# A deformable-convolution kernel in which a tap outside the image lends its gather slot to its mirror image

**Profile.** One profiled execution on the slowest core, in us unless ns is written; L12 is line 12 of the kernel. 1 busy time (PEld: TensorE's weight loads), 2 busy tenths in 40 slices (PEclk: granted clock), 3 DMA queues, 4 the chain that ended last, 5 costly groups with the idle time before them and its releaser, 6 DMA issues.

```text
span 2933.2 us, 69824 instructions
## 1 busy us (share of the span) xinstructions
PE 2308.8 (79%) x21314; PEld 1757.2 (60%) x21314; DVE 2023.3 (69%) x3571; ACT 891.6 (30%) x1404; POOL 1685.6 (57%) x1539
## 2 busy tenths in 40 slices
PE   3756597367969896989698969896989698969867
PEld 2433243266657666766676766676667566756746
DVE  6999606644777667766876786678667866696545
ACT  1323004201423332343233324332433243323122
POOL 0000002177767776777677767766777677756772
PEclk9877798677989998999899989998999899989978
DMA  5100120112121212221212221222222212311210
GB/s 113 43 29 29 33 72 0 57 46 49 48 88 46 53 47 91 48 53 45 92 49 51 54 85 46 52 67 65 50 51 81 63 48 52 92 44 41 48 48 18
DMA packets 81316, 160.19 MB, mean 55 GB/s; under 512 B 41663, under 2 KB 46189, under 8 KB 78685
## 3 DMA queue, kind: packets, MB, share of 16 engines
q0 software_dynamic: 49056, 99.65, 13.8%
q1 hardware_dynamic: 22592, 50.90, 4.9%
q10 hardware_dynamic: 9134, 3.81, 0.7%
HBM read 122.80 MB, written 31.46 MB: 53 GB/s over the span
## 4 chain that ended last, share of the span: by engine, by line
PE 56%; DVE 20%; issue 14%; ACT 3%; POOL 3%; POOLq 2%; DMA 1%; DVEq 1%; ACTq 0%; SPq 0%
PE psum L666 15%; PE psum L683 14%; PE psum L560 7%; PE psum L544 5%; PE psum L506 4%; PE psum L647 4%; POOL arena L421 3%; PE psum L531 2%; PE psum L569 2%; PE psum L532 1%; PE psum L525 1%; ACT arena L857 1%; POOLq L433 1%; ACT arena L852 1%; PE psum L636 1%
## 5 line engine op out<-in xcount | busy, mean ns | idle before, releaser
L421 POOL DMA_INDIRECT arena<-corner_table,arena x1519 | 1664.8, 1096 | 719.0 <-issue 569.9
L1342 DVE TENSOR_TENSOR arena<-arena 128x1152 f32<-128x1152 f32 x448 | 582.5, 1354 | 150.6 <-POOLq L406 108.8
L666 PE MATMUL psum<-ident,arena 128*128 128x128 f32 x4608 | 587.0, 283 | 75.8 <-DVE arena L1342 74.4
L683 PE MATMUL psum<-arena 128*128 128x128 f16 x9216 | 545.0, 222 | 61.6 <-issue 53.7
L666 PEld LDWEIGHTS psum<-ident,arena 128*128 128x128 f32 x4608 | 529.0, 147 | 97.8 <-issue 96.9
L683 PEld LDWEIGHTS psum<-arena 128*128 128x128 f16 x9216 | 537.5, 99 | 71.3 <-issue 70.7
L852 ACT ACTIVATE arena<-psum,biasT,w1scale 128x512 f32<-128x512 f32 x512 | 355.3, 781 | 41.5 <-PE psum L544 40.1
L896 ACT ACTIVATE arena<-psum 128x384 f16<-128x384 f32 x192 | 94.1, 490 | 869.9 <-PE psum L636 831.7
L394 POOL MEMSET arena<- 128x16128 f32 x1 | 13.6, 13552 | 477.1 <-DVE scaling L1397 477.1
L560 PE MATMUL psum<-arena,w 128*64 128x512 f32 x1024 | 248.0, 605 | 0.0
L1315 DVE TENSOR_SCALAR arena<-arena,pixel 128x1152 f16<-128x1152 f16 x512 | 225.4, 515 | 3.5 <-ACT arena L896 3.5
(11 more groups left out here) (225 smaller groups left out, 2863.9 us busy)
## 6 DMA issues: line engine op xcount, KB each, us to landing
corner_table<-arena SPq DMA_DIRECT2D x64, 448.0 KB
arena<-corner_table,arena POOLq DMA_INDIRECT x1519
arena<-c_dft SPq DMA_DIRECT2D x16, 1024.0 KB, 4.8
arena<-L_ffn_W ACTq DMA_DIRECT2D x4, 512.0 KB
out_dram<-X SPq DMA_DIRECT2D x8, 256.0 KB
w<-L_ffn_W ACTq DMA_DIRECT2D x2, 512.0 KB
arena<-c_taps SPq DMA_DIRECT2D x1, 392.0 KB
wout<-L_conv_out_w ACTq DMA_DIRECT2D x4, 64.0 KB
```

Source lines behind the costliest of these rows:

```text
L421: pool.indirect_dma_start(out=ring[:, slot, k, :], out_offset=None, in_=table_rows_of[parity], in_offset=bass.IndirectOffsetOnAxis(ap=ista ...
L666: mm = nc.tensor.matmul(P_TA[g // 4][:, g % 4 * P:(g % 4 + 1) * P], prod[:, slot, k, :], ident[:, :], start=(k == 0), stop=(k == K - 1), i ...
L683: mm = nc.tensor.matmul(P_PICK[p][:, k * P:(k + 1) * P], onehot[:, i, p * PCOLS + k * P:p * PCOLS + (k + 1) * P], tab16[:, part, g, i, :], ...
L1342: V.tensor_tensor(prod[:, slot].rearrange("p k (q c) -> p (k q) c", q=4), ring[:, place].rearrange("p k (q c) -> p (k q) c", q=4), weights ...
```

**Old kernel.**

| | before |
|---|---|
| median of three executions | 2940.47 us (2939.86 to 2940.99) |
| profiled execution: its own time, its span | 2935.0 us, 2933.2 us |
| TensorE matmul busy | 2308.8 us (79%) |
| VectorE busy | 2023.3 us (69%), 3571 instructions |
| ScalarE busy | 891.6 us (30%) |
| GpSimd busy | 1685.6 us (57%), 1539 instructions, of them 1519 gathers |
| the chain that ended last, by engine | PE 56%, DVE 20%, issue 14%, ACT 3%, POOL 3%, POOLq 2% |
| mean granted clock of TensorE | 0.905 of full speed |

**Reference program.**

```python
deform = (x @ qd_w + qd_b).reshape(b_, h_, w_, G, K, 2)
scale = (x @ qs_w).reshape(b_, h_, w_, G, K, 1) + dscale
deform = (deform + prior) * jax.nn.sigmoid(scale) * MAX_SCALE
weights = (x @ qw_w + qw_b).reshape(b_, h_, w_, G, K)
# in the sampling: four corners, each with its weight and validity
def gather(yi, xi):
    valid = ((yi >= 0) & (yi < h_) & (xi >= 0) & (xi < w_)).astype(v.dtype)
    yc = jnp.clip(yi, 0, h_ - 1).astype(jnp.int32)
    xc = jnp.clip(xi, 0, w_ - 1).astype(jnp.int32)
    return v[bidx, yc, xc, gidx] * valid[..., None]
return jnp.einsum('bhwgkc,bhwgk->bhwgc', samp, weights)
```

**Patch.** The order of the taps puts horizontal mirror images next to each other: (0, 2), (6, 8) and (3, 5) in the grid's numbering are places 0-1, 2-3 and 4-5. In the five masked groups (`GM = 5`), for each pixel whose first tap of a pair is uncovered (outside the image), that slot takes over the second tap's row index, corner weights and cover, and the second tap's weights and cover become zero there. The sum over the taps is the same. A gather of the second tap is skipped when no pixel of the tile is left that needs it. All the added instructions run on VectorE, at the end of `samples(b)`, once per image; their scratch lies in parts of `D` that are free by then.

```diff
@@ -53,7 +53,8 @@
 KC = 4
 KL = K - KC
 GROUP_ORDER = (2, 0, 1, 3, 4, 5, 6, 7)
-TAP_ORDER = (0, 2, 6, 8, 1, 3, 5, 7, 4)
+TAP_ORDER = (0, 2, 6, 8, 3, 5, 1, 7, 4)
+GM = GD - GA
 LAG = 2
 ORDER = [*range(GP - 1), *range(GP, 4), GP - 1, *range(4, G)]
 PLACE = [ORDER.index(g) for g in range(G)]
@@ -76,7 +77,7 @@
 G_COL = V_COLS + D_COLS
 W_COLS = G_COL + 2 * E
 W_GROUPS = (slice(0, V_COLS), slice(V_COLS, G_COL), slice(G_COL, W_COLS))
-CONV_LINKS, GATE_LINKS, SUM_LINKS, PREP_LINKS, NORM_LINKS, MASK_LINKS = 16, 10, 4, 24, 17, 3
+CONV_LINKS, GATE_LINKS, SUM_LINKS, PREP_LINKS, NORM_LINKS, MASK_LINKS = 16, 10, 4, 29, 17, 3
 
 
 def constants():
@@ -213,6 +214,8 @@
         moved = [beside(lo, GA, KL, 4) for lo in (144, 184, 224, 72)]
         rest = beside(130, GA, KL)
         hat1, u1 = pos, sg
+        uncovered, step = beside(144, GM, 3), beside(160, GM, 3)
+        lent, lent_cover = beside(176, GM, 3, 4), beside(240, GM, 3)
         XX = two(T, 2 * C)
         XN, xc = XX[:, :, 0:C], XX[:, :, C:]
         stat, inverse = two(2, T), two(2, T)
@@ -1279,7 +1282,35 @@
                 link(V.tensor_tensor(cover, hat0[:, :, GP * K:, :], hat1[:, :, GP * K:, :], ALU.add))
                 link(V.tensor_tensor(cover_all, cover[:, :, :, 0], cover[:, :, :, 1], ALU.mult))
                 loose = cover_all[:, :, 0:GA * K].rearrange("p t (g k) -> p t g k", g=GA)[:, :, :, KC:K]
-                V.tensor_tensor(loose, loose, rest, ALU.mult).then_inc(p_cov, 1)
+                link(V.tensor_tensor(loose, loose, rest, ALU.mult))
+
+
+                masked = slice((GP + GA) * K, G * K)
+
+                def halves(v):
+
+                    by_tap = v.rearrange("p t (g k) -> p t g k", g=GM)[:, :, :, 0:6].rearrange("p t g (k two) -> p t g k two", two=2)
+                    return by_tap[:, :, :, :, 0], by_tap[:, :, :, :, 1]
+
+                kept, given = halves(cover_all[:, :, GA * K:])
+                kept_row, given_row = halves(idx[:, slots, GA * K:GD * K])
+                by_weight = w4[:, slots, masked, :].rearrange("p t (g k) q -> p t g k q", g=GM)[:, :, :, 0:6, :].rearrange(
+                    "p t g (k two) q -> p t g k two q", two=2)
+                link(V.tensor_scalar(uncovered, kept, 0.0, None, ALU.is_equal))
+                V.tensor_tensor(step, given_row, kept_row, ALU.subtract)
+                V.tensor_tensor(lent_cover, given, uncovered, ALU.mult)
+                for g in range(GM):
+                    lending = V.tensor_tensor(lent[:, :, g], by_weight[:, :, g, :, 1, :],
+                                              uncovered[:, :, g].unsqueeze(3).broadcast_to([P, T, 3, 4]), ALU.mult)
+                link(lending)
+                link(V.tensor_tensor(step, step, uncovered, ALU.mult))
+                V.tensor_tensor(kept_row, kept_row, step, ALU.add)
+                for g in range(GM):
+                    V.tensor_tensor(by_weight[:, :, g, :, 0, :], by_weight[:, :, g, :, 0, :], lent[:, :, g], ALU.add)
+                    lending = V.tensor_tensor(by_weight[:, :, g, :, 1, :], by_weight[:, :, g, :, 1, :], lent[:, :, g], ALU.subtract)
+                link(lending)
+                V.tensor_tensor(kept, kept, lent_cover, ALU.add)
+                V.tensor_tensor(given, given, lent_cover, ALU.subtract).then_inc(p_cov, 1)
                 wait_alone(dve, p_cov, b + 1)
                 assert count[0] == PREP_LINKS, count
```

**Predicted.** The prediction took VectorE to set the pace where the change acts, at the end of each preparation: 2940 us before, plus 50 us of added instructions, minus 6 us for lost gathers, gives 2984 us, range 2956 to 2999.

**After the run.** Run time went up by 0.71%.

The changed kernel takes 2957.20 us (2954.72 to 2964.62, five executions) against 2939.86 us for the kernel before in the same comparison: the ratio is 1.0071, 95% interval 1.0051 to 1.0090. It is slower by about 17 us by the medians; the interval spans 15 to 26 us. The profiled execution took 2956.17 us, with a span of 2954.4 us against 2933.2 before.

The account below looks back on a forecast made before the run.

Parts of the forecast that it names:

- whatever is put at the end of the preparation costs its full length: End of each image's preparation: added VectorE work delays TensorE, VectorE and GpSimd by its full length, all on the path.
- the added work lasts 6.2 us per image, 50 us in all: End of each preparation: 22 VectorE instructions, 5.9 us, or 6.2 us with hand-overs of five dependent steps; eight images, 50 us.
- 30 to 60 gathers go, and they give back 6 us, in the last image: Masked groups: 30 to 60 of 1519 gathers go, giving 6 us where VectorE waits for GpSimd, mostly in the last image.
- the forecast's reasons for the number: Masked groups: middle offsets free slots only at upper and lower image edges; with wide offsets second taps are rarely fetched.
- VectorE's waits for GpSimd, 108.8 us, mostly into the last image: Whole kernel: VectorE waits 108.8 us for GpSimd, mostly in the last image, whose stretch TensorE no longer fills.
- in the loop fewer gathers shorten nothing: Loop: losing gathers of 1.4 us each shortens nothing, since TensorE is busy 76 of 80 us there.
- The other side that was named, GpSimd pacing the loop: Loop: GpSimd sets the pace, 100 lost gathers take 140 us against 50 added, ending at 2850 us; faster given 0.06.

**Why the prediction was right on the direction and wrong on the size.**

**The main cause of the slowdown.** The change puts 22 VectorE instructions at the end of each image's preparation, ahead of the matmul that sums the cover, and TensorE, VectorE's own next products and GpSimd's next indices all wait for them. With these instructions in place but nothing lent and every gather still made, the kernel took 2974.43 us against 2938.20 us, ratio 1.0120 (1.0103 to 1.0137), 36 us more; with them twice, 76 us more. TensorE's wait ahead of the cover matmul grew from 168.3 to 204.9 and 240.4 us. The measured outcome, 2957.20 us against 2939.86 us, is this cost less what 61 lost gathers give back, 14 us by the ratios or 19 us by the medians of the two comparisons, and 9 us between two executions in which TensorE ran at about the same granted clock (0.901 and 0.900).

**Forecast: whatever is put at the end of the preparation costs its full length.** This held nearly. In five of the six middle images, the distance from one preparation to the next grew by 4.3 us on average for the 4.7 us that the added instructions last, and by 8.5 us for 9.3 us when they were put in twice, both without any lending. That the totals of 36 and 76 us still reach the full length goes with the one other middle image and the end of the kernel, which grew by more in the profiled executions (12.5 and 8.7 us, then 18.5 and 13.7 us); in that image VectorE came to wait for gathers.

**Forecast: the added work lasts 6.2 us per image, 50 us in all. This term was mis-sized.** It measures 4.7 us per image, about 37 us in all. The forecast summed the durations of 22 instructions, each as if it ran alone. These were well estimated: the recorded ones add up to 46 us, against 47 us forecast before hand-overs. But the instructions overlap. VectorE's timeline of the changed kernel in the last image shows how they follow each other (start and duration in us):

```profile
2613.89 0.24 DVE L1285 TENSOR_TENSOR arena<-arena 128x80 f32<-128x80 f32 x1
2614.17 0.23 DVE L1299 TENSOR_SCALAR arena<-arena 128x120 f32<-128x120 f32 x1
2614.60 0.30 DVE L1300 TENSOR_TENSOR arena<-arena 128x120 f32 x1 [0.20 <-DVE arena L1299]
2614.82 0.29 DVE L1301 TENSOR_TENSOR arena<-arena 128x120 f32<-128x120 f32 x1
2615.03 0.92 DVE L1303 TENSOR_TENSOR arena<-arena 128x96 f32<-128x96 f32 x5
2615.98 0.28 DVE L1306 TENSOR_TENSOR arena<-arena 128x120 f32<-128x120 f32 x1
2616.30 0.30 DVE L1307 TENSOR_TENSOR arena<-arena 128x120 f32 x1
2616.51 0.25 DVE L1309 TENSOR_TENSOR arena<-arena 128x96 f32 x1
2616.68 0.25 DVE L1310 TENSOR_TENSOR arena<-arena 128x96 f32 x1
2616.85 0.25 DVE L1309 TENSOR_TENSOR arena<-arena 128x96 f32 x1
...
2618.31 0.30 DVE L1312 TENSOR_TENSOR arena<-arena 128x120 f32<-128x120 f32 x1
2618.53 0.29 DVE L1313 TENSOR_TENSOR arena<-arena 128x120 f32<-128x120 f32 x1
```

From the end of L1285 at 2614.13 to the end of L1313 at 2618.82 it is 4.69 us. Each instruction of 128x96 is recorded with 0.25 us, but the next one, which does not wait for it, starts 0.17 us after it; two that depend on each other, like L1306 and L1307, start 0.32 us apart. The trace of the kernel before had it already: four independent instructions of 128x80, 0.24 us each when recorded singly, took 0.70 us together, while L1245 and L1246, of which each needs the one before it, start 0.27 to 0.28 us apart.

```profile
2576.16 0.70 DVE L1241 TENSOR_TENSOR arena<-arena 128x80 f32<-128x80 f32 x4
2576.89 0.20 DVE L1243 TENSOR_SCALAR arena<-arena 128x80 f32<-128x80 f32 x1
2577.13 0.24 DVE L1245 TENSOR_TENSOR arena<-arena 128x80 f32<-128x80 f32 x1
2577.41 0.24 DVE L1246 TENSOR_TENSOR arena<-arena 128x80 f32<-128x80 f32 x1
```

The Trainium skill, "Vector Engine (DVE) Microarchitecture Reference", section "Measured stream behaviour on trn2", gives about 1.04 ns per column plus about 75 ns per instruction once instructions overlap in the queue, from streams of 4-byte integers with 1024 to 8192 columns. By that section of the Trainium skill 96 columns would step at an estimated 175 ns and 120 columns at 200 ns; the trace agrees nearly, with 170 and 210 to 220 ns for fp32.

**Forecast: 30 to 60 gathers go, and they give back 6 us, in the last image. The number was nearly right, 61; what they are worth was mis-sized.** They give back 14 to 19 us by the comparisons named above. With 60 gathers taken away (one tap never fetched in the five masked groups, its samples left out) and nothing added, the kernel took 2919.65 us against 2938.20 us, 19 us less, ratio 0.9935 (0.9921 to 0.9948). Which groups and tiles lost their gathers was not measured, so the forecast's reasons for the number stay untested.

The forecast put VectorE's waits for GpSimd, 108.8 us, mostly into the last image. That was misread: 68.1 us lie in the first image, ahead of which no other image's work fills the time, and 40.7 us after the last preparation. Yet the last image is where the gain shows. There GpSimd, once its indices are staged, issues most gathers 1.25 us after one another, and with 60 gathers fewer the stretch to the end shrank by 11.3 us; seven of the 60 lay in the last image, which is 8.8 us at that pace. The distance from the first preparation to the second shrank by only 1.1 us, although VectorE's waits for GpSimd in it fell by 8.3 us.

A second place of gain appears only with the added work: in one middle image the first gather starts 4.8 us later and VectorE waits for gathers, 9.1 us with the instructions alone. The distance between preparations there was 303.9 us, and 294.8 us with the lending, which takes that wait away. From the instructions alone to the lending, the end went from 349.9 to 341.2 us with four gathers fewer in the last image, 5 us at 1.25 us each, and the distance from the first preparation to the second from 285.2 to 280.5 us. For this distance gathers are not shown to be the cause: VectorE waited no less for them (62.2 and 64.9 us), while TensorE was busy 210.1 and 202.9 us with the same matmuls, at granted clocks of 0.79 and 0.82. The three differences, 4.7, 9.1 and 8.7 us, sum to 22.5 us, above the 14 to 19 us of the comparisons; the profiled execution with the instructions alone was its slowest, 2981.09 us. How the gain divides between gathers and clock stays open.

**Forecast: in the loop fewer gathers shorten nothing.** Without added work this held: the six middle distances from one preparation to the next average 290.5 us with 60 gathers fewer, 48 of them there, and 290.2 us with all. With the added work it failed for the one middle image above.

**Forecast: 2984 us, 44 us slower, range 2956 to 2999 us.** The time lies at the range's lower edge, and the loss, 17 us, is less than half of the forecast. Both mis-sized terms erred the same way, about 13 us of VectorE work too much and 8 to 13 us of gathers too little. The other side that was named, GpSimd pacing the loop, was not the case: with 60 gathers fewer and nothing added, the loop was no shorter and GpSimd's wait for staged indices rose from 130.6 to 206.4 us.

**What to carry to other kernels.**

When small instructions are added to an engine on the path, cost those that do not wait for each other by the distance between their starts, which the timeline shows, and not by their recorded durations. Split the wait for a helper engine by stretch before pricing less work for it: here the steady loop gave nothing for it, and the last pass, where nothing else fills the time, at least its full price. A wait is not yet a price: in the first pass the waits fell by 8.3 us and the time by 1.1 us. Work that delays the helper's start can also make a pass wait where none waited before, as one of six did here.

**What the runs showed of the hardware.**

Independent VectorE instructions overlap: of 128x96 elements in fp32, with 0.25 us recorded for one, they follow each other at 0.17 us, so the sum of the recorded times of the added instructions, 46 us, is more than the 37 us that they take. GpSimd issues indirect gathers of 64 KB most often at one per 1.25 us when it waits for nothing else, 0.94 us recorded as busy and 0.30 us as issue, so its busy share understates how full it is.
